# Spline weights: two of three matrices by TensorE over diagonals, the norm in the same block

### Which function is being tuned?

```
w = 0.5 * (2.0 * p1 + (p2 - p0) * f + (2.0 * p0 - 5.0 * p1 + 4.0 * p2 - p3) * f2
           + (3.0 * p1 - p0 - 3.0 * p2 + p3) * f3)          # p0..p3: neighbouring control points
gate = jnp.einsum('bsh,ih->bsi', layernorm(x), gate_w)
up = jnp.einsum('bsh,ih->bsi', layernorm(x), up_w)
x = x + jnp.einsum('bsi,hi->bsh', silu(gate) * up, down_w)
```

### What does the change do?

`spline_weights` now holds all 16 tiles of the basis, and its block contains the parts of `layer_norm` as well. For the first two matrices the tap's control points are put on a diagonal (128x128, one per tap and matrix): VectorE builds those of the first matrix in one multiplication of 128x640 per tile, ScalarE those of the second in five scaled copies. TensorE multiplies the basis by the diagonals, five matmuls of 256 columns that accumulate in PSUM, which yields the sum already turned. VectorE sums the third matrix as before, and TensorE turns it. Tiles 0 to 3 stand each behind one batch of the norm, and tiles 4 to 15 follow. The order of `layer_norm` on VectorE is: statistics of batch b + 1, normalisation of batch b, then what is put behind it.

```diff
@@ -1192,16 +1192,21 @@
 
 
 
+
     ident = keep["ident"]
+    DIAGONAL = 2
     with ExitStack() as ctx:
         def sb(n, shape, dt=FP32):
             return ctx.enter_context(nc.sbuf_tensor("spl_" + n, shape, dt))
-        basis = sb("basis", [P, 2, SPL_TAPS, P])
+        basis = sb("basis", [P, SPL_TILES, SPL_TAPS, P])
         points = sb("points", [P, SPL_TILES, 3, SPL_TAPS])
-        rows = sb("rows", [P, 2, 3, P])
+        diag = sb("diag", [P, 2, DIAGONAL, SPL_TAPS, P])
+        rows = sb("rows", [P, 2, P])
         loaded, basis_loaded = sem("spl_points_loaded"), [sem(f"spl_basis_loaded{i}") for i in range(2)]
-
-        step, ready, turned, stored = sem("spl_step"), sem("spl_ready"), sem("spl_turned"), sem("spl_stored")
+        step, diag_ready, diag_act, multiplied = sem("spl_step"), sem("spl_ready"), sem("spl_diag_act"), sem("spl_multiplied")
+        turned, stored = sem("spl_turned"), sem("spl_stored")
+        ln_vector, ln_gpsimd, ln_tensor, ln_scalar, _ = layer_norm(nc, ctx, sem, 1, keep["x"], keep["xnT"], ident, banks[0:4])
+        W = banks[4:8]
         block = ctx.enter_context(nc.Block())
 
         @block.sync
@@ -1209,49 +1214,83 @@
             sp.dma_start(points[:], ins["spl_points"]).then_inc(loaded, 16)
             for a in range(SPL_TILES):
                 if a >= 2:
-                    sp.wait_ge(ready, a - 1)
-                sp.dma_start(basis[:, a % 2], ins["spl_basis"][a]).then_inc(basis_loaded[a % 2], 16)
+                    sp.wait_ge(basis_loaded[a % 2], 16 * (a // 2))
+                sp.dma_start(basis[:, a], ins["spl_basis"][a]).then_inc(basis_loaded[a % 2], 16)
+
+        block.gpsimd(ln_gpsimd)
 
         @block.vector
         def _(dve):
-
-            dve.wait_ge(loaded, 16)
-            for a in range(SPL_TILES):
+            def diagonal(a):
+                if a == 0:
+                    dve.wait_ge(loaded, 16)
+                elif a >= 2:
+                    dve.wait_ge(multiplied, a - 1)
+                shape = (P, SPL_TAPS, P)
+                nc.vector.tensor_tensor(diag[:, a % 2, 0], ident[:].unsqueeze(1).broadcast_to(shape),
+                                        points[:, a, 0, :].unsqueeze(2).broadcast_to(shape), ALU.mult).then_inc(diag_ready, 1)
+
+            def third(a):
                 dve.wait_ge(basis_loaded[a % 2], 16 * (a // 2 + 1))
                 if a >= 2:
                     dve.wait_ge(turned, a - 1)
                 for k in range(SPL_TAPS):
-                    for m in range(3):
-                        dst, scalar = rows[:, a % 2, m, :], points[:, a, m, k:k + 1]
-                        if k == 0:
-                            nc.vector.tensor_scalar(dst, basis[:, a % 2, k, :], scalar, None, ALU.mult).then_inc(step, 1)
-                        else:
-                            dve.wait_ge(step, (a * SPL_TAPS + k - 1) * 3 + m + 1)
-                            nc.vector.scalar_tensor_tensor(dst, basis[:, a % 2, k, :], scalar, dst, ALU.mult, ALU.add).then_inc(step, 1)
-                dve.wait_ge(step, (a + 1) * SPL_TAPS * 3)
-                nc.vector.nop().then_inc(ready, 1)
+                    dst, scalar = rows[:, a % 2, :], points[:, a, 2, k:k + 1]
+                    if k == 0:
+                        nc.vector.tensor_scalar(dst, basis[:, a, k, :], scalar, None, ALU.mult).then_inc(step, 1)
+                    else:
+                        dve.wait_ge(step, a * SPL_TAPS + k)
+                        nc.vector.scalar_tensor_tensor(dst, basis[:, a, k, :], scalar, dst, ALU.mult, ALU.add).then_inc(step, 1)
+            def tile(a):
+                diagonal(a)
+                third(a)
+            ln_vector(dve, behind=tile)
+            for a in range(B, SPL_TILES):
+                tile(a)
 
         @block.tensor
         def _(pe):
-            for a in range(SPL_TILES):
-                pe.wait_ge(ready, a + 1)
-                if a >= 2:
-                    pe.wait_ge(stored, 3 * (a - 1))
-                for m in range(3):
-                    last = nc.tensor.transpose(banks[a % 2][:, m * P:(m + 1) * P], rows[:, a % 2, m, :], ident[:])
-                last.then_inc(turned, 1)
+            def tile(a):
+                pe.wait_ge(diag_ready, a + 1)
+                pe.wait_ge(diag_act, a + 1)
+                pe.wait_ge(basis_loaded[a % 2], 16 * (a // 2 + 1))
+                if a >= 4:
+                    pe.wait_ge(stored, 3 * (a - 3))
+                out = W[a % 4][:, 0:DIAGONAL * P].rearrange("p (m r) -> p m r", m=DIAGONAL)
+                for k in range(SPL_TAPS):
+                    last = nc.tensor.matmul(out, basis[:, a, k, :], diag[:, a % 2, :, k, :], start=(k == 0), stop=(k == SPL_TAPS - 1))
+                last.then_inc(multiplied, 1)
+                pe.wait_ge(step, (a + 1) * SPL_TAPS)
+                nc.tensor.transpose(W[a % 4][:, DIAGONAL * P:3 * P], rows[:, a % 2, :], ident[:]).then_inc(turned, 1)
+            ln_tensor(pe, lambda b: tile(b))
+            for a in range(B, SPL_TILES):
+                tile(a)
 
         @block.scalar
         def _(act):
-            per = P // CK
-            for a in range(SPL_TILES):
+            def diagonal(a):
+                if a >= 2:
+                    act.wait_ge(multiplied, a - 1)
+                for k in range(SPL_TAPS):
+                    last = nc.scalar.activation(diag[:, a % 2, 1, k, :], ident[:], ACT.Copy, scale=points[:, a, 1, k:k + 1])
+                last.then_inc(diag_act, 1)
+
+            def store(a):
+                if a + 2 < SPL_TILES:
+                    diagonal(a + 2)
+                per, cols = P // CK, P // FF1
                 act.wait_ge(turned, a + 1)
                 for m, dst in enumerate((keep["wg1"], keep["wu1"])):
                     nc.scalar.activation(dst[:].rearrange("p h i -> p i h")[:, a * per:(a + 1) * per, :],
-                                         banks[a % 2][:, m * P:(m + 1) * P].rearrange("p (i h) -> p i h", h=CK), ACT.Copy).then_inc(stored, 1)
-                cols = P // FF1
+                                         W[a % 4][:, m * P:(m + 1) * P].rearrange("p (i h) -> p i h", h=CK), ACT.Copy).then_inc(stored, 1)
                 nc.scalar.activation(keep["wd1"][:].rearrange("p i c -> p c i")[:, a * cols:(a + 1) * cols, :],
-                                     banks[a % 2][:, 2 * P:3 * P].rearrange("p (c i) -> p c i", i=FF1), ACT.Copy).then_inc(stored, 1)
+                                     W[a % 4][:, 2 * P:3 * P].rearrange("p (c i) -> p c i", i=FF1), ACT.Copy).then_inc(stored, 1)
+            act.wait_ge(loaded, 16)
+            for a in range(2):
+                diagonal(a)
+            ln_scalar(act, store)
+            for a in range(B, SPL_TILES):
+                store(a)
 
 
 def norm_phase(nc, sem, banks, keep, use):
@@ -1959,7 +1998,6 @@
                     keep[name] = sb(second, name, [P, CK, SPL_OUT])
                 keep["wd1"] = sb(second, "wd1", [P, FF1, C])
                 spline_weights(nc, sem, banks, keep, ins)
-                norm_phase(nc, sem, banks, keep, 1)
                 ffn(nc, sem, banks, keep, "ff1", keep["wg1"], keep["wu1"], keep["wd1"], SPL_OUT,
                     beside=lambda inside: dequantise(nc, inside, sem, keep, ins))
             attention(nc, sem, banks, keep, ins)
```

### What did one profiled run look like?

One profiled execution on the slowest core, in us unless ns is written; L12 is line 12 of the kernel. 1 busy time (PEld: TensorE's weight loads), 2 busy tenths in 40 slices (PEclk: granted clock), 3 DMA queues, 4 the chain that ended last, 5 costly groups with the idle time before them and its releaser, 6 DMA issues. The chain is left out here.

```text
span 3178.0 us, 61670 instructions
## 1 busy us (share of the span) xinstructions
PE 2831.8 (89%) x17732; PEld 1826.7 (57%) x17732; DVE 2198.5 (69%) x5582; ACT 1399.1 (44%) x4007; POOL 1760.1 (55%) x4461
## 2 busy tenths in 40 slices
PE   4399999999999999999999999999828968999988
PEld 3266666666666666666666666666615534444345
DVE  4477878878788788878778888788573146666421
ACT  2245555555454554555555555555311102556611
POOL 1577777777777777777777777777302033330000
PEclk8699999999999999999999999999958978999989
DMA  2122122121221222121221211211020033211000
GB/s 65 29 57 59 38 63 54 43 62 44 55 57 48 51 52 56 41 60 54 50 60 39 63 54 44 62 44 47 10 68 32 0 97 91 76 54 39 2 1 26
DMA packets 265907, 154.80 MB, mean 49 GB/s; under 512 B 219488, under 2 KB 238944, under 8 KB 264672
## 3 DMA queue, kind: packets, MB, share of 16 engines
q1 hardware_dynamic: 264384, 149.60, 17.9%
q10 hardware_dynamic: 1152, 0.69, 0.1%
HBM read 116.52 MB, written 33.29 MB: 47 GB/s over the span
## 5 line engine op out<-in xcount | busy, mean ns | idle before, releaser
L885 POOL TENSOR_TENSOR gd_tmp<-gd_W,gd_dg 128x60 f32<-128x60 f32 (+24 forms) x1984 | 550.9, 278 | 309.2 <-DMA gd_dg<-lt_blocks 157.3
L888 POOL TENSOR_TENSOR gd_W<-gd_W,gd_tmp 128x60 f32<-128x60 f32 (+24 forms) x1984 | 565.7, 285 | 157.6 <-POOL gd_tmp L885 1.7
L481 PE MATMUL bank<-xnT,gd_wvz 128*128 128x512 f32 x1024 | 483.4, 595 | 19.0 <-DMA gd_wvz<-in_w_vz 16.0
L924 DVE SCALAR_TENSOR_TENSOR gd_cvv<-bank,gd_cw,gd_cvv 128x511 f32<-128x511 f32 (+2 forms) x384 | 284.6, 741 | 67.4 <-ACT gd_cvv L730 65.0
L924 DVE SCALAR_TENSOR_TENSOR gd_kq<-bank,gd_cw,gd_kq 128x511 f32<-128x511 f32 (+2 forms) x384 | 287.2, 748 | 36.0 <-ACT gd_kq L725 25.2
L469 PE MATMUL bank<-xnT,gd_wkq 128*128 128x512 f32 x512 | 251.2, 620 | 58.3 <-DVE gd_zs L947 33.6
L481 PEld LDWEIGHTS bank<-xnT,gd_wvz 128*128 128x128 f32 x1024 | 184.9, 191 | 153.2 <-issue 142.6
L1836 DVE TENSOR_REDUCE at_mx<-bank 128x1 f32<-128x512 f32 (+3 forms) x352 | 208.6, 637 | 79.9 <-PE bank L1612 69.2
L518 PE MATMUL bank<-gd_wo,gd_gated 128*128 128x256 f32 x1040 | 258.4, 382 | 1.7 <-DVE x L1010 0.9
L1711 ACT ACTIVATE at_prob<-bank 128x512 f32<-128x512 f32 x320 | 180.1, 596 | 111.5 <-PE bank L1628 61.0
L796 ACT ACTIVATE gd_qss<-bank,gd_gt 128x128 f32<-128x128 f32 x384 | 120.3, 364 | 233.9 <-PE bank L599 233.9
(11 more groups left out here) (211 smaller groups left out, 6136.3 us busy)
## 6 DMA issues: line engine op xcount, KB each, us to landing
gd_gm<-decay_rows SPq DMA_DIRECT2D x64, 512.0 KB, 3.7
gd_dg<-lt_blocks SPq DMA_DIRECT2D x256, 128.0 KB, 2.7
q_parts<-at_parts SPq DMA_DIRECT2D x24, 384.0 KB, 3.4
at_qp<-q_parts SPq DMA_DIRECT2D x8, 1152.0 KB
gd_wvz<-in_w_vz SPq DMA_DIRECT2D x16, 512.0 KB, 4.4
lt_blocks<-gd_Nt SPq DMA_DIRECT2D x256, 32.0 KB, 1.7
xt_blocks<-gd_W SPq DMA_DIRECT2D x256, 32.0 KB, 2.0
gd_XTa<-xt_blocks SPq DMA_DIRECT2D x256, 32.0 KB, 2.1
```

What stands on the lines that cost most here:

```text
L481: last = nc.tensor.matmul(PJ[m % 2][:], wvz[:, c, m * D:(m + 1) * D], xnT[:, c, b * T:(b + 1) * T], start=(c == 0), stop=(c == CK - 1))
L885: nc.gpsimd.tensor_tensor(part, W[:, 0:rows, s:s + 1].broadcast_to((P, rows, cols)), dg[:, s:s + 1, s + 1:].broadcast_to((P, rows, cols)), ...
L888: last = nc.gpsimd.tensor_tensor(W[:, 0:rows, s + 1:], W[:, 0:rows, s + 1:], part, ALU.add)
L924: return nc.vector.scalar_tensor_tensor(dst[:, s:], bank[:, 0:T - s], cw[b][:, n, k:k + 1], dst[:, s:], ALU.mult, ALU.add)
```

### How long did it take before?

| quantity | before |
|---|---|
| median of three runs | 3188.3 us (3185.08 to 3195.68) |
| profiled execution | 3179.76 us |
| its span | 3178.0 us |
| TensorE, VectorE, ScalarE, GpSimd busy, of the span | 89%, 69%, 44%, 55% |
| spline stage, from 2330 to 2375 us: VectorE busy | 14.07 to 14.31 us of each 15 us |
| the same: TensorE busy, granted clock | 3.08 to 3.61 us of each 15 us, 0.50 |
| norm stage, from 2390 to 2400 us: VectorE, TensorE busy, clock | 9.72 and 4.93 us of 10 us, 0.50 |
| feed-forward, from 2410 to 2420 us: TensorE busy, clock | 10.00 us of 10 us, 1.00 |

### What was expected?

VectorE was taken to bound the spline stage: 16 tiles of 2.7 us (43 us), 13 us of norm and about 2 us at the end start the feed-forward 27.5 us earlier, giving 3161 us, range 3150 to 3173.

### Did it help?

The kernel now needs 1.2% less time.

| quantity | before | after |
|---|---|---|
| median | 3189.02 us (3185.08 to 3195.68, 4 runs) | 3150.03 us (3149.52 to 3158.26, 4 runs) |
| ratio after / before, 95% interval | | 0.9882 (0.9858 to 0.9905) |
| span of the profile | 3178.0 us | 3148.4 us |
| ahead of the stretch (start of the span to the first load of the spline block) | 2317.24 us | 2324.20 us |
| the stretch (first load of the spline block to the first feed-forward matmul) | 86.63 us | 54.73 us |

A forecast was written before the change was run, and what follows sets the result against it.

The forecast's parts named there:

- That VectorE bounds the stage, before and after: Spline stage: VectorE 94% busy before the change; after it, the other engines fit below VectorE's 2.7 us a tile.
- VectorE's new tile at 2.7 us: Spline sums on VectorE: multiplication 0.83 us, third matrix's five dependent steps 0.28 and 1.87 us; 16 tiles are 43 us.
- The norm at 13 us of VectorE and 2 us at the end: VectorE's norm keeps 3.2 us per batch, 13 us for four; last transpose, three stores and change of blocks about 2 us.
- TensorE at 1.2 us a tile, 2.4 us at half clock: Spline tile on TensorE: five matmuls of 256 columns, priced by 1.96 us for four of 512; one transpose more.
- ScalarE at 0.21 us an instruction, 1.7 us a tile: Spline tile on ScalarE: eight instructions following each other every 0.21 us, 1.7 us and a wait, below VectorE's 2.7 us.
- The feared 0.42 us a copy: ScalarE's scaled copies: if unpipelined at 0.42 us, ScalarE takes 3.4 us a tile and the gain falls to about 17 us.
- The feared way to slower: Feed-forward, bound by TensorE, starts at half clock and stays there some 35 us: 3196 us; slower given 0.02.

### Why was the prediction right, and where a step missed?

The main cause: VectorE set the length of the spline stage, and the change takes work from it. With VectorE summing all three matrices again and all else kept, the stretch from the spline block's first load to the first feed-forward matmul took 74.9 us, against 54.7 us with the change and 86.6 us before. So 20.2 of the 31.9 us come from the two sums that went to TensorE. Of the other 11.7 us, 5.1 us are VectorE's wait at the end of each tile, which the change dropped (4.06 us a tile before, 3.74 us with the wait gone and the same fifteen steps). The last 6.6 us, by subtraction, are the norm beside the sums and the start that no longer waits for the basis. With the norm put back into a block of its own the stretch took 62.5 us, 7.75 us more than with the change; 0.9 us of that are waits for TensorE, which the kernel with three sums on VectorE does not have. The 5.1 us are a difference between two traces, not a run of their own.

The forecast was 3161 us with 3150 to 3173; 3150.03 us was measured, inside the range by 0.03 us, which is luck. Of the 11 us by which it came out lower, 4.4 us are the stretch, and some 6.4 us lie outside it: the forecast started from a median of 3188.3 us, 3101.7 us without the stretch, where the changed kernel's median leaves 3095.3 us. Step by step:

- That VectorE bounds the stage, before and after: borne out. With the second diagonal moved to VectorE, 0.74 us more a tile, the stretch grew by 11.7 us, which is 16 times as much.
- VectorE's new tile at 2.7 us: a little too long. The multiplication of 128x640 took 0.818 us for an estimate of 0.83 (in plain proportion the 692 ns of 128x512 would give 0.865), and the dependent steps came every 0.386 us ((1.51 - 0.352) / 3) as expected. But the sum added whole durations, where each instruction starts before the one ahead of it has ended unless it needs its result: the tile's period is 2.48 us. Four dependent steps also have four handovers of 40 ns, where the 1.87 us of the sum hold five. Sixteen times 0.22 us are 3.5 us of the 4.4 us by which the stretch came out shorter than the forecast; the other 0.9 us are rounding in the forecast's sum, whose terms add up to 58.2 us and not 59.1.
- The norm at 13 us of VectorE and 2 us at the end: borne out. 54.73 us less 16 times 2.48 us leave 15.0 us for both.
- TensorE at 1.2 us a tile, 2.4 us at half clock: wrong by a factor of two. The row of four 128x512 records at 1.96 us was read as four matmuls, but the code issues two there; a 32-bit matmul leaves two records (a transpose leaves one). Five matmuls of 256 columns are ten records, 2.3 to 2.4 us at full clock and 3.97 us at half. The Trainium skill, FP8 and Floating Point Precision, section TensorE Precision Notes, has true FP32 take four passes through the array. The trace agrees: 5 x 256 columns x 4 at 2.4 GHz are 2.13 us, by an estimate from that rule, beside the 2.32 us of ten records at a clock of 1.00.
- ScalarE at 0.21 us an instruction, 1.7 us a tile: too little. The five scaled copies took 1.57 us, one every 0.296 us, and with the three stores ScalarE was busy for 9.92 of 10 us from 2355 to 2365 us. The feared 0.42 us a copy, which would have made ScalarE the bound at 3.4 us a tile, did not come. The Trainium skill, ScalarE: Activation LUTs, section What ACT_TABLE_LOAD costs, says that a per-partition scale or bias makes an instruction about 93 ns longer and that neighbours overlap by about 93 ns. For the overlap the trace agrees: the copies last 389 ns each and start 0.296 us apart. For the longer instruction no run here compares like with like: the stores, without such a scale, follow at 0.21 us, but they read PSUM and last 0.38 to 0.43 us each.
- What was not forecast: the forecast held the half clock to be nearly harmless, because it had TensorE at half its price. At half clock a tile takes TensorE 3.97 us for the matmuls alone, and 16 of them are 64 us, more than the whole stretch took. The forecast came out because the clock rose: granted 0.50 to 0.52 until 2335 us, 0.83 over the next 10 us, in which it fell back to 0.50 once, after TensorE had been idle for 2.36 us, and 1.00 from 2345 us on, while before it stayed at 0.50 with TensorE a fifth busy. The Trainium skill, TensorE: Matmul & The Clock Gate, section Part 1: The HAM clock gate, calls the throttled clock the default that activity releases, and the rows agree. Meanwhile VectorE did the norm's share, so that the slow start cost it no wait at all; with the norm in a block of its own it waited 0.9 us for TensorE. A whole stretch at half clock would have lost most of the gain: 7.1 us before the first tile, 63.5 us of matmuls and 5.9 us for the transposes of three batches of the norm are 76.5 us at least, which would leave at most 10 of the 31.9 us. That is an estimate from these durations, not a run. That the forecast held with TensorE at half its price is therefore luck too.
- The feared way to slower, a feed-forward that starts at half clock, did not come: its first two matmuls of 512 columns took 1.96 us, as in the first profile of the kernel before. In a second profile of that kernel they took 3.75 us, at a granted clock of 0.50, and with three sums on VectorE 3.35 us. In both the clock was 1.00 within 4 us, so the start at half clock is real, but it cost 1.4 to 1.8 us and not the feared 35.
- The 39 us between the medians are more than the 31.9 us of the stretch. The kernel before ran at medians of 3189.0 and 3183.3 us in two sessions; against the second, the changed kernel's 3150.0 us are 33 us less. Most of the rest thus lies in the first median of before. In single profiles what moves is the delta rule ahead of the stretch (2317 to 2331 us in six profiles, longest where the kernel was changed, for which no run shows a reason) and the part behind it (769 to 777 us).

### What carries over to other kernels?

Count an engine's instructions from the code and its records from the trace before dividing: a price taken per record is half the price of a 32-bit matmul here. When work moves from a full engine to an idle one, price the receivers at the clock that they have at that point, and look at what makes it rise; here TensorE ended within 10% of being the new bound, 2.27 us against 2.48, and ScalarE about as near. And take a period from start to start of the same instruction in two neighbouring tiles, not from a sum of durations.

### What did the runs show of the hardware that was not expected?

- Where VectorE's steps took three sums in turn, they followed each other every 0.27 us (12 in 3.24 us); where each step needed the one just ahead, every 0.386 us. The dependence costs some 0.12 us a step, at a duration of 0.35 us.
- A wait of VectorE for its own last result, followed by a `nop` that signals it, left the engine idle by 0.23 us; the tile was 0.32 us longer than in the kernel without it. A semaphore raised by the last step itself released TensorE without stopping VectorE.
- TensorE's granted clock was at its lower level (0.50, 1.2 GHz) when the new block began. It reached the upper one (1.00, 2.4 GHz) at 2335 us, after TensorE had been busy without a gap since 2329.5 us, was back at 0.50 by 2342 us, after 2.36 us of idle time that ended at 2340.95 us, and at 1.00 again from 2345 us on. In the kernel before, with TensorE a fifth busy, it stayed at the lower level from 2325 us to the end of the sums.
